# Embedding pass with two-part float32r products and patches laid out transposed in a Trainium2 kernel

## The edit

The host lays the images out as (image, 128, 6, 196), so the patch transposes and their copies go. Every operand of the token products and of the projections is kept as two float32r tensors: the value rounded to float32r, and the difference from it. A product becomes three matmuls (high by high, high by low, low by high). For the patches ScalarE makes the rounded part (`pa`) and VectorE alone the difference (`pb`), for the normalized tokens likewise (`xa`, `xb`); the weights are split once at the start. The statistics of an image come one step later than before, the pipeline is four steps deep in place of three, the token sums have two PSUM buffers, and the copy of the values goes from VectorE to ScalarE. Of the steps of VectorE and TensorE the lines after the change are shown.

```diff
 def embed_pass(nc, n, A, scr):
     R = 4
+    DEPTH = 4
+    PAIRS = ((0, 0), (0, 1), (1, 0))
     with ExitStack() as ctx:
         m = Memory(nc, ctx, R)
-        patches = m.sb("e_patches", [PT, R, 2, INPUT])
-        wmap = m.sb("e_wmap", [128, KC, D])
-        wqkv = m.sb("e_wqkv", [CH + 1, 3, 2, CH])
+        patches = m.sb("e_patches", [128, R, KC, PATCHES])
+        wraw = m.sb("e_wraw", [128, KC, D])
+        wmap = m.sb("e_wmap", [128, 2, KC, D], F32R)
+        wqraw = m.sb("e_wqraw", [CH + 1, 3, 2, CH])
+        wqkv = m.sb("e_wqkv", [CH + 1, 2, 3, 2, CH], F32R)
...
-        ptT = m.sb("e_ptT", [128, 2, KC, SP])
+        pa = m.sb("e_pa", [128, 2, KC, SP], F32R)
+        pb = m.sb("e_pb", [128, 2, KC, SP], F32R)
...
-        xT = m.sb("e_xT", [CH + 1, 2, 2, SP])
+        xa = m.sb("e_xa", [CH + 1, 2, 2, SP], F32R)
+        xb = m.sb("e_xb", [CH + 1, 2, 2, SP], F32R)
...
-        tpp = [m.ps(f"e_tp{i}", [128, 2, PATCHES]) for i in range(3)]
-        tokp = m.ps("e_tokp", [TT, 2, D])
-        statp = m.ps("e_statp", [TT, 2])
-        xtp = m.ps("e_xtp", [128, 512])
+        tokp = [m.ps(f"e_tokp{i}", [TT, 2, 256]) for i in range(2)]
+        statp = m.ps("e_statp", [TT, 512])
+        xtp = m.ps("e_xtp", [CH, 512])
         qp = m.ps("e_qp", [CH, 2, SP])
         kp = m.ps("e_kp", [CH, 2, SP])
-        vp = xtp[0:TT, 0:2 * D].rearrange("p (t d) -> p t d", t=2)
-        xtv = xtp[0:CH, 0:2 * SP].rearrange("p (c s) -> p c s", c=2)
+        vpp = m.ps("e_vp", [TT, 512])
+        vp = vpp[:, 0:2 * D].rearrange("p (t d) -> p t d", t=2)
+        xtv = xtp[:, 0:2 * SP].rearrange("p (c s) -> p c s", c=2)
+        halves = ((pa, pb), (xa, xb))
...
             def step(c):
-
                 if c.inside(n):
-                    sp.wait_ge(turned.sem, turned.at(c - 4))
-                    sp.dma_start(patches[:, c.place], A["x"][c.number].rearrange("(t p) i -> p t i", t=2)).then_inc(loaded.of(c), 16)
-
-                b = c - 3
+                    sp.wait_ge(rest_v.sem, rest_v.at(c - 4))
+                    sp.dma_start(patches[:, c.place], A["x"][c.number]).then_inc(loaded.of(c), 16)
+                b = c - 4
                 if b.inside(n):
                     sp.wait_ge(v_copied.sem, v_copied.at(b))
                     sp.dma_start(scr["tv1"][b.number], tv[:, b.place]).then_inc(stored.of(b), 16)
                     sp.wait_ge(low.sem, low.at(b))
                     sp.dma_start(scr["qk1"][b.number].rearrange("i c a p s -> p (i c a) s"),
                                  parts[:, b.place].rearrange("p i c a s -> p (i c a) s")).then_inc(stored.of(b), 16)
-            pipeline(sp, n, 3, R, step)
+            pipeline(sp, n, DEPTH, R, step)
...
             act.wait_ge(const, 16 * 7)
-            act.wait_ge(ready, READY1)
-
-            def step(c):
-                c = c - 1
-                u = c.parity
-                b = c - 2
-                if b.inside(n):
-                    act.wait_ge(x_turned.sem, x_turned.at(b))
-                    nc.scalar.copy(xT[0:CH, u], xtv).then_inc(x_copied.sem, 1)
+            act.wait_ge(ready, READY_E)
+
+            def step(c):
+                b2, b3 = c - 2, c - 3
+                if b2.inside(n):
+                    act.wait_ge(mean_s.sem, mean_s.at(b2))
+                    for t in range(2):
+                        nc.scalar.activation(junk[:, t], tv[:, b2.place, 0, t], ACT.Square, bias=st[:, b2.parity, 1:2],
+                                             accum_out=st[:, b2.parity, 2 + t:3 + t]).then_inc(squares.sem, 1)
+                if b3.inside(n):
+                    act.wait_ge(x_turned.sem, x_turned.at(b3))
+                    nc.scalar.copy(xa[0:CH, b3.parity], xtv).then_inc(x_high.sem, 1)
+                if b2.inside(n):
+                    act.wait_ge(var_p.sem, var_p.at(b2))
+                    nc.scalar.activation(st[:, b2.parity, 4:5], statp[:, 1:2], ACT.Sqrt, bias=eps[:, 0:1]).then_inc(std.sem, 1)
                 if c.inside(n):
-                    for i in range(2):
-                        act.wait_ge(turned.sem, turned.at(c, i + 1))
-                        nc.scalar.copy(ptT[:, u, 2 * i:2 * i + 2, 1:1 + PATCHES], tpp[i][:]).then_inc(turned_a.sem, 1)
-                b = c - 1
-                w = 1 - u
-                if b.inside(n):
-                    act.wait_ge(mean_s.sem, mean_s.at(b))
-                    for t in range(2):
-                        nc.scalar.activation(junk[:, t], tv[:, b.place, 0, t], ACT.Square, bias=st[:, w, 1:2],
-                                             accum_out=st[:, w, 2 + t:3 + t]).then_inc(squares.sem, 1)
-                b = c - 2
-                if b.inside(n):
-                    act.wait_ge(stored.of(b - 4), stored.at(b - 4))
+                    act.wait_ge(loaded.of(c), loaded.at(c))
+                    act.wait_ge(embedded.sem, embedded.at(c - 2))
+                    nc.scalar.copy(pa[:, c.parity, :, 1:1 + PATCHES], patches[:, c.place]).then_inc(rounded.sem, 1)
+                if b3.inside(n):
+                    act.wait_ge(stored.of(b3 - 4), stored.at(b3 - 4))
                     for i, (done, p) in enumerate(((q_done, qp), (k_done, kp))):
-                        act.wait_ge(done.sem, done.at(b))
-                        split_high(nc.scalar, parts[:, b.place, i, :, place_of(i, 0)], p[:], SCALES[i]).then_inc(high.sem, 1)
-                b = c - 1
-                if b.inside(n):
-                    act.wait_ge(var_p.sem, var_p.at(b))
-                    nc.scalar.activation(st[:, w, 4:5], statp[:, 1:2], ACT.Sqrt, bias=eps[:, 0:1]).then_inc(std.sem, 1)
-            pipeline(act, n, 3, R, step)
+                        act.wait_ge(done.sem, done.at(b3))
+                        split_high(nc.scalar, parts[:, b3.place, i, :, place_of(i, 0)], p[:], SCALES[i]).then_inc(high.sem, 1)
+                    act.wait_ge(v_done.sem, v_done.at(b3))
+                    nc.scalar.copy(tv[:, b3.place, 1], vp).then_inc(v_copied.sem, 1)
+            pipeline(act, n, DEPTH, R, step)
...
+            nc.vector.tensor_copy(wmap[:, 0], wraw[:]).then_inc(ready, 1)
+            nc.vector.tensor_copy(wqkv[:, 0], wqraw[:]).then_inc(ready, 1)
+            dve.wait_ge(ready, READY_FILL)
+            nc.vector.tensor_tensor(wmap[:, 1], wraw[:], wmap[:, 0].bitcast(F32), ALU.subtract).then_inc(ready, 1)
+            nc.vector.tensor_tensor(wqkv[:, 1], wqraw[:], wqkv[:, 0].bitcast(F32), ALU.subtract).then_inc(ready, 1)
...
+            def step(c):
+                b1, b2, b3 = c - 1, c - 2, c - 3
+                if b2.inside(n):
+                    w = b2.parity
+                    dve.wait_ge(mean_p.sem, mean_p.at(b2))
                     nc.vector.tensor_copy(st[:, w, 1:2], statp[:, 0:1]).then_inc(mean_s.sem, 1)
+                    dve.wait_ge(mean_s.sem, mean_s.at(b2))
+                    nc.vector.scalar_tensor_tensor(out=xc[:, w], in0=tv[:, b2.place, 0], scalar=st[:, w, 1:2], in1=lnw[:],
                                                    op0=ALU.add, op1=ALU.mult).then_inc(centred.sem, 1)
+                if b3.inside(n):
+                    dve.wait_ge(x_high.sem, x_high.at(b3))
+                    nc.vector.scalar_tensor_tensor(out=xb[0:CH, b3.parity], in0=xtv, scalar=1.0,
+                                                   in1=xa[0:CH, b3.parity].bitcast(F32), op0=ALU.mult,
+                                                   op1=ALU.subtract).then_inc(x_low.sem, 1)
                 if b2.inside(n):
+                    w = b2.parity
+                    dve.wait_ge(std.sem, std.at(b2))
                     nc.vector.reciprocal(st[:, w, 5:6], st[:, w, 4:5]).then_inc(rstd.sem, 1)
+                    dve.wait_ge(rstd.sem, rstd.at(b2))
+                    dve.wait_ge(centred.sem, centred.at(b2))
                     nc.vector.scalar_tensor_tensor(out=xn[:, w], in0=xc[:, w], scalar=st[:, w, 5:6], in1=lnb[:],
                                                    op0=ALU.mult, op1=ALU.add).then_inc(normed.sem, 1)
+                if b1.inside(n):
+                    dve.wait_ge(embedded.sem, embedded.at(b1))
+                    dve.wait_ge(stored.of(b1 - 4), stored.at(b1 - 4))
+                    nc.vector.scalar_tensor_tensor(out=tv[:, b1.place, 0], in0=tokp[b1.parity][:, :, 0:D], scalar=1.0,
+                                                   in1=posb[:], op0=ALU.mult, op1=ALU.add,
+                                                   accum_out=st[:, b1.parity, 0:1]).then_inc(tokens.sem, 1)
+                if b3.inside(n):
+                    for i, (p, done) in enumerate(((qp, q_done), (kp, k_done))):
+                        dve.wait_ge(high.sem, high.at(b3, i + 1))
+                        dve.wait_ge(low.sem, low.at(b3 - 2, i + 1))
+                        nc.vector.scalar_tensor_tensor(out=rest[:, b3.parity, i], in0=p[:], scalar=SCALES[i],
+                                                       in1=parts[:, b3.place, i, :, place_of(i, 0)], op0=ALU.mult,
```

(165 more changed lines are left out.)

12 lines of the change are left out of this document (removed).

## What the kernel has to compute

```python
patches = images.reshape(n, N_PATCHES ** 2, INPUT_D)          # (128, 196, 768)
tokens = jnp.einsum('npi,di->npd', patches, W_map) + b_map    # (128, 196, 192)
cls = jnp.broadcast_to(class_token[None], (n, 1, HIDDEN_D))
tokens = jnp.concatenate([cls, tokens], axis=1)
tokens = tokens + positional_embeddings(SEQ, HIDDEN_D)[None]
mean = jnp.mean(tokens, axis=(-2, -1), keepdims=True)
var = jnp.var(tokens, axis=(-2, -1), keepdims=True)
x = (tokens - mean) / jnp.sqrt(var + LN_EPS) * ln_w + ln_b
xh = x.reshape(n, SEQ, N_HEADS, D_HEAD)                       # (128, 197, 12, 16)
q = jnp.einsum('bshd,hed->bshe', xh, Wq) + bq[None, None]
k = jnp.einsum('bshd,hed->bshe', xh, Wk) + bk[None, None]
v = jnp.einsum('bshd,hed->bshe', xh, Wv) + bv[None, None]
```

## The kernel as it stood

| what | value |
|---|---|
| time, median of 3 (lowest, highest) | 5393.0 us (5356.2, 5535.24) |
| time of the profiled execution, its span | 5290.16 us, 5288.1 us |
| TensorE clock granted, mean of the span | 0.959 |
| busy share of the span: PE, DVE, ACT, POOL | 94%, 63%, 52%, 35% |
| 300 to 900 us (inside the embedding), busy: PE, DVE, ACT, POOL | 600.00, 340.43, 251.07, 231.86 us |
| granted clock in 300 to 900 us | 1.00 |
| 12 patch transposes of one image, on TensorE | 1.17 us |
| 2 variance products of one image (4 records) | 0.43 us |
| GpSimd on one image: 0.51, 0.87, 0.84, 0.88 us | 3.10 us |

### Its profile

One profiled execution on the slowest core, in us unless ns is written; L12 is line 12 of the kernel. 1 busy time (PEld: TensorE's weight loads), 2 busy tenths in 40 slices (PEclk: granted clock), 3 DMA queues, 4 the chain that ended last, 5 costly groups with the idle time before them and its releaser, 6 DMA issues. The chain is left out here.

```text
span 5288.1 us, 158284 instructions
## 1 busy us (share of the span) xinstructions
PE 4969.5 (94%) x48885; PEld 4273.0 (81%) x48951; DVE 3312.6 (63%) x9371; ACT 2767.1 (52%) x7044; POOL 1825.7 (35%) x2821
## 2 busy tenths in 40 slices
PE   8999999889999999999997999999999888879987
PEld 7999999867777777777776888888888666669965
DVE  4555555566666666666655666666666578870057
ACT  3444444345555555555553555555555478874345
POOL 2333333323333333333331222222222256651135
PEclk9999999989999999999997999999999899999965
DMA  5666666666666666666645666666666323239977
GB/s 141 173 174 173 175 174 174 159 129 152 152 151 152 151 152 151 151 152 151 151 117 116 133 130 132 131 131 132 130 132 130 76 82 88 86 92 276 276 215 229
DMA packets 701721, 789.04 MB, mean 149 GB/s; under 512 B 362639, under 2 KB 514989, under 8 KB 701646
## 3 DMA queue, kind: packets, MB, share of 16 engines
q1 hardware_dynamic: 701646, 788.10, 62.4%
HBM read 518.50 MB, written 265.72 MB: 148 GB/s over the span
## 5 line engine op out<-in xcount | busy, mean ns | idle before, releaser
L710 DVE TENSOR_REDUCE a_mx<-a_sq 99x2 f32<-99x394 f32 x1536 | 797.8, 561 | 171.7 <-PE a_sq L764 166.1
L710 DVE TENSOR_REDUCE c_mx<-c_sq 99x2 f32<-99x198 f32 (+1 forms) x1536 | 656.3, 462 | 259.8 <-PE c_sq L764 245.5
L662 ACT ACTIVATE a_ex<-a_sk 99x792 f32<-99x792 f32 (+1 forms) x768 | 639.1, 832 | 207.9 <-PE a_sk L794 176.2
L662 ACT ACTIVATE c_ex<-c_sk 99x792 f32<-99x792 f32 (+1 forms) x768 | 511.0, 665 | 332.1 <-PE c_sk L794 227.0
L399 PE MATMUL e_tokp<-e_wmap,e_ptT 128*99 128x192 f32 x3072 | 531.5, 330 | 1.0 <-ACT e_ptT L304 1.0
L399 PEld LDWEIGHTS e_tokp<-e_wmap,e_ptT 128*99 128x99 f32 x3072 | 492.8, 167 | 2.6 <-ACT e_ptT L304 1.3
L764 PE MATMUL a_sq<-a_ks,a_qs 96*99 96x198 bf16 x3072 | 432.0, 256 | 38.3 <-DVE a_vx L694 26.7
L761 PE MATMUL c_sq<-c_maskb,c_identb 99*99 99x198 bf16 x1536 | 381.7, 260 | 40.7 <-DVE c_bout L700 27.2
L794 PE MATMUL a_sk<-a_qs,a_ks 99*99 99x198 bf16 (+1 forms) x3072 | 408.4, 255 | 6.9 <-issue 6.2
L764 PE MATMUL c_sq<-c_ks,c_qs 96*99 96x99 bf16 (+1 forms) x3072 | 413.8, 231 | 0.0
L600 POOL CAST c_mxp<-c_mxr 12x198 bf16<-12x198 f32 x128 | 43.2, 338 | 1028.4 <-DVE c_mxr L717 1028.4
(11 more groups left out here) (182 smaller groups left out, 11599.9 us busy)
## 6 DMA issues: line engine op xcount, KB each, us to landing
e_patches<-in_x SPq DMA_DIRECT2D x128, 588.0 KB
x_w<-in_fc SPq DMA_DIRECT2D x128, 576.0 KB, 5.7
scr_qk<-e_parts SPq DMA_DIRECT2D x128, 445.5 KB
scr_qk<-a_parts SPq DMA_DIRECT2D x128, 445.5 KB
scr_tv<-e_tv SPq DMA_DIRECT2D x128, 297.0 KB
a_tv<-scr_tv SPq DMA_DIRECT2D x128, 297.0 KB
scr_tv<-a_res SPq DMA_DIRECT2D x128, 297.0 KB
c_tv<-scr_tv SPq DMA_DIRECT2D x128, 297.0 KB
```

The lines of the kernel that those rows point to most:

```text
L662: nc.scalar.activation(to, of, ACT.Exp).then_inc(exped.sem, 1)
L710: nc.vector.reduce_max(mx[:, b2.parity, qt, h:h + 2], sq[f % 2][:, :, 0:width], AX.X).then_inc(maxed.sem, 1)
```

## On the chip

Slower: a run takes 4.6% more time than it did.

| | before | after |
|---|---|---|
| time, median of 10 (lowest, highest) | 5401.95 us (5286.4, 5535.24) | 5564.62 us (5543.62, 5582.95) |
| ratio, with 95% interval | | 1.0458 (1.0408 to 1.0508) |
| span of the profiled execution | 5288.1 us | 5567.6 us |
| mean granted TensorE clock of it | 0.959 | 0.880 |

The medians differ by 163 us (3.0%); the ratios in this document, here 4.6%, compare each kernel's fast executions only, those within 1.5% of its fastest. The ten times of the changed kernel lie within 40 us of each other, and those of the kernel before spread over 250 us.

A forecast was written before the change was run, and what follows sets the result against it. The embedding's loop through VectorE was to bound: 3.0 + 0.2 + 0.7 + 0.48 + 1.14 + 2.5 + 0.2 = 8.2 us an image, 50 us over 128 images and some 10 for setup, so 5450 us from 5393, range 5290 to 5620.

The forecast's parts named there:

- The rest of the program is untouched: Everything outside the embedding: claimed to stay as it was, so no time was set down for it.
- A float32r product goes at bfloat16's pace, 0.087 us: Token products on TensorE: likeliest case, 0.087 us each, so 36 take 3.0 us an image.
- The rivals, in which a float32r product costs 0.107 us by its weight load or two cycles a column: Token products: 9.1 us an image, 5570 in all, or 11.5 us, 5870; slower by over 2% had 0.36.
- The order closes a loop: TensorE's next token products wait for the low parts, which VectorE makes last: Embedding: a loop through VectorE, not TensorE's own 5.7 us of work, sets the time of an image, 8.2 us.
- The low parts take 2.5 us beside GpSimd: VectorE's low parts in the embedding, 1,176 columns: GpSimd's 3.1 us of work slows them to 2.5 us.
- The 1.5 us given for VectorE alone: Low parts if GpSimd doesn't hold VectorE up: 1.5 us, loop 7.2 us, about 5325 in all; faster by over 2% had 0.17.
- 8.2 us an image: Embedding: sum of the loop's terms for one image, 0.4 us more than before.
- The 60 us that I forecast for the embedding and its setup: Embedding: 50 us more over 128 images, some 10 more for a deeper pipeline and weights to be split.

## Afterwards

### Why the prediction was right and wrong

The main cause of the measured time isn't in the embedding. In the changed kernel the routing stage, whose text is unchanged, runs at 1.2 GHz from about 16 us behind its burst of 24 filler products to its end: a step takes 6.07 us instead of some 4.07. The trace shows it for one execution, and the mean clocks of the others (0.880 to 0.884) agree. With two more filler products a step there and nothing else, the changed kernel takes 5314.58 us instead of 5564.62. The stage does so because VectorE's program ahead of it is longer by five instructions (up to multiples of 256): the kernel before, with five idle instructions on VectorE and its embedding as it was, takes 5528 to 5540 us in four of four executions. Four of seven of the unchanged kernel beside it did so too, so the count over all runs carries more: with VectorE's code in the new place 20 of 20 executions lost the clock early (read from their mean clocks), with it in the old place 13 of 36. How a place in the program does this stays open.

- *"The rest of the program is untouched"*, so nothing was set down for it. This is the step that failed. The text was untouched, its place in the program wasn't, and neither was the clock. With two more filler products a routing step in both, the kernels take 5284.94 and 5314.58 us: 30 us are the embedding's. Of the 163 us between the medians (5401.95 and 5564.62) the other 133 are a clock that the kernel before loses at a varying moment (5280 to 5541 us) and the changed one at once. The page before had a warning: three times from 5356.2 to 5535.24 us beside a profiled execution of 5290.16 us with the clock at 2.4 GHz in the routing. Here that spread of 4.6% was one stage whose clock was kept or lost, and a change far ahead of it decided which.
- *A float32r product goes at bfloat16's pace, 0.087 us.* Right: three of them, on one block of the patches, went by in 0.27 us at 2.4 GHz. The 36 products of an image with the two of the variance among them took 3.64 us (602.07 to 605.71 us), where I had put 3.2 for both: 3.34 for the products instead of 3.0 (0.093 us each) and 0.30 for the variance instead of 0.2. The rivals, in which a float32r product costs 0.107 us by its weight load or two cycles a column, fell.
- *The order closes a loop: TensorE's next token products wait for the low parts, which VectorE makes last.* Right. TensorE waits for them at every image, 75.4 us in 75 images, and one turn in the timeline is the sum of the terms named: 3.64 for the products, 0.83 to the start of ScalarE's high part, 0.50 for it, 0.18 to the first remainder, 0.96 for both, 1.37 for the low parts, 0.06: 7.54 us.
- *The low parts take 2.5 us beside GpSimd.* Wrong: 1.37 us. GpSimd was held up instead, as the rows below show. This term was 1.1 us too long. The 1.5 us given for VectorE alone came close, but isn't what its source gives: 0.62 us for 384 columns is 1.9 for 1,176 in proportion.
- *8.2 us an image.* It measured 8.0, and that was luck. The granted clock in the embedding fell from 1.00 to 0.93, and the trace shows what that costs. From one low-part operation to the next, 48 of the 74 turns between 300 and 900 us took 7.4 to 7.6 us, all at a granted clock of 1.00, and 26 took 9.0 to 9.1, all at 0.81; the mean is 8.02. I had left the clock out of the sum here too, some 0.55 us an image, and put the products and the variance 0.44 too short; the low parts made the sum 1.1 too long. Misses of opposite sign nearly cancel. TensorE, never idle there before, now waits in every image, which may be why the clock falls; no run here shows it. The 60 us that I forecast for the embedding and its setup measured 30.
- *5450 us, 5290 to 5620.* The time lies in the range, but for a reason that it didn't contain: the rivals that widened it upwards were slow float32r products, and those fell.

A short and a long turn of the embedding in the changed kernel, by windows (the last three numbers are the granted clock, the share of the DMA engines and GB/s):

```profile
608.18:615.68 7.50, 6.43 (x72) 6.22 (x71) 5.02 (x12) 4.13 (x11) 4.38 (x5) 1.00 0.70 181
615.68:624.67 8.99, 7.95 (x71) 7.74 (x71) 5.02 (x11) 4.08 (x11) 4.38 (x5) 0.81 0.71 182
```

The timeline of the changed kernel in one turn of the loop, ScalarE, VectorE and GpSimd:

```profile
606.54 0.50 ACT L173 ACTIVATE e_parts<-e_qp 96x396 bf16<-96x396 f32 x1 [0.45 <-PE e_qp L437]
...
607.22 0.57 DVE L381 SCALAR_TENSOR_TENSOR e_rest<-e_qp,e_parts 96x396 f32<-96x396 f32 x1 [0.65 <-ACT e_parts L173]
...
607.70 0.56 DVE L381 SCALAR_TENSOR_TENSOR e_rest<-e_kp,e_parts 96x396 f32<-96x396 f32 x1
607.98 1.95 POOL L287 CAST e_parts<-e_rest 96x396 bf16<-96x396 f32 x1 [3.02 <-DVE e_rest L381]
608.18 1.37 DVE L386 TENSOR_TENSOR e_pb<-e_patches,e_pa 128x1176 fp32r<-128x1176 f32 x1
...
609.61 0.42 PE L401 MATMUL e_tokp<-e_wmap,e_pa 128*99 128x192 f32 x2 [1.07 <-DVE e_pb L386]
```

GpSimd's cast, 0.51 us before the change, takes 1.95 and ends at 609.93, 0.38 behind VectorE's subtraction (609.55); TensorE starts 0.06 us behind that subtraction. The Trainium skill says in "SBUF — State Buffer", "Who interferes with whom", that a VectorE instruction with two SBUF inputs contends with a GpSimd instruction that reads SBUF, that the port pair they share is an exclusive lock, and that the order of issue decides which one waits. The lock agrees with these rows: the cast is 1.44 us longer, about the whole 1.37 of the subtraction. The order doesn't show in the recorded starts, and there these rows decide: GpSimd's is 0.20 us earlier, and it was GpSimd that waited.

### What to carry to other kernels

Before a change is judged, look at the spread of the kernel before: where equal executions differ by per cents, find the stage whose clock differs, and steady it first (here with two filler products a step), in both kernels. Otherwise what is measured is which side that stage falls on; here 30 us of difference in the embedding came out as 163. Code that is moved is not always the same code: here five instructions on one engine, 3 ms ahead of a stage in which TensorE waited 0.7 to 1.2 us a step, cost up to 250 us. And where a new loop makes an engine wait that never waited before, look at the granted clock turn by turn, not at its mean.

### What the runs showed of the hardware

- In the routing of the changed kernel TensorE was busy for 625 of 660 us at 1.2 GHz and the clock didn't come back for the rest of the stage; in the kernel before it was busy for 354 of 440 us at 2.4 GHz and, in that execution, kept it. So a large busy share was no sign of a high clock: at 1.2 GHz the same work takes longer. The Trainium skill says in "TensorE: Matmul & The Clock Gate", "What's actually happening", that the throttled state is the default and that activity releases it. The burst agrees: the transposes behind it take 0.34 us instead of 0.51. The 95% busy share at 1.2 GHz released nothing, and here the measurement decides.
- Whether the second wait behind the burst was 0.96 to 0.97 us or 1.18 to 1.25 us went with VectorE's place in its program in all six traces without added fillers: long in the changed kernel and in the two kernels whose VectorE code was moved by five idle instructions, short in the kernel before, in the changed kernel with its code behind the embedding moved back, and in the kernel before with only TensorE's code moved. Why VectorE starts one instruction 0.22 us later there isn't shown by any trace; a fetch of its program at that point is a guess.
- That long and short waits are what decides about the clock was shown only in so far as shorter waits and more work on TensorE (two fillers a step, which take 0.43 us of each wait) held it in 20 of 20 executions. The fillers changed both at once. The alternation of long and short waits isn't needed: with only TensorE's code moved the waits were 0.97, 0.96 and 0.86 us, and the clock fell in the same step.
- A float32r product of 192 columns left one record, where a float32 one left two, and went by in 0.09 us at 2.4 GHz. The token products of an image went from 4.13 us (24 records of float32) to 3.34 (36 of float32r); the loop through VectorE and the clock in the embedding took that back.
